# A rounded 128x704 row tile turned by a transposing DMA instead of by TensorE, for 28 of 32 tiles

### What is the reference?

```python
def _quant_input(x):
    s = 127.0 / jnp.clip(jnp.max(jnp.abs(x), axis=-1, keepdims=True), 1e-05, None)
    return jnp.clip(jnp.round(x * s), -128.0, 127.0) / s

def _L0_cond_ref(v, q, W3, b3, W2, b2):
    q_emb = jax.nn.relu(q @ W3 + b3)
    v_sum = jnp.sum(v, axis=1, keepdims=True)
    x = (v.shape[1] * v + v_sum) * q_emb[:, None, :]
    return jax.nn.relu(x @ W2 + b2)

def _L0_ffn_ref(x, w13, w2, norm_w):
    xq = _quant_input(x)
    x1, x3 = jnp.split(jnp.einsum('bsd,fd->bsf', xq, w13), 2, axis=-1)   # 256 -> 2 x 704
    gated = jnp.square(jax.nn.relu(x1)) * x3
    iq = _quant_input(_rmsnorm(gated, norm_w, NORM_EPS))
    return jnp.einsum('bsh,dh->bsd', iq, w2)                              # 704 -> 256

# x is (128, 32, 256), cond_1024 is (128, 128)
return x + _L0_ffn_ref(_L0_cond_ref(x, cond_1024, W3, b3, W2, b2), w13, w2, norm_w)
```

### What was edited?

For tiles 2 to 29 (all that run in the loop among them) PE no longer turns the gated row. SP waits until the row is rounded, and issues a transposing DMA from `gq` to a new SBUF buffer `turned`, between its store of the output and its load of the residual. ACT makes `iqT` out of `turned` instead of PSUM, after a wait that the down product of the buffer's last use is done. Tiles 0, 1, 30 and 31 are turned as before.

```diff
+        turned = sb("turned", [P, 2, TURNS, P], I16)
+        DMA_FROM, DMA_TO = 2, TILES - 2
+        def by_dma(t):
+            return not isinstance(t.i, int) or DMA_FROM <= t.index < DMA_TO
+        def turns_before(t):
+            return t.index + 1 if t.index < DMA_TO else t.index + 1 - (DMA_TO - DMA_FROM)
+        def wait_turned(engine, t):
+            if by_dma(t):
+                engine.wait_ge(turned_ready[t.j], (t.i * (UNROLL // 2) + (t.c // 2 + 1) - DMA_FROM // 2) * 16)
+            else:
+                engine.wait_ge(turn_g_ready, turns_before(t))
...
                     sp.dma_start(out_t[bass.ds(t.index, 1), :, :], y[:, slot(t), :]).then_inc(y_stored[t.j], 16)
+                t = s.ahead(-1)
+                if t.live and by_dma(t):
+                    done(sp, gq_ready, t)
+                    sp.sem_inc(turn_asked, 1)
+                    sp.dma_start_transpose(turned[:, t.j, :, :], gq[:, t.j, :].bitcast(I16)).then_inc(turned_ready[t.j], 16)
                 t = s.ahead(1 - DOWN_BEHIND)
...
-                if s.ahead(-TURN_BEHIND).live and not s.first_is(TILES + 1):
+                if s.ahead(-TURN_BEHIND).live and not s.first_is(TILES + 1) and not by_dma(s.ahead(-TURN_BEHIND)):
                     turn_gated(s.ahead(-TURN_BEHIND))
...
             def leave_turn(t):
-                done(act, turn_g_ready, t)
+                wait_turned(act, t)
+
+                done(act, out_ready, t.ahead(-2))
+                pairs = turned[:, t.j, :, :].rearrange("p k n -> p (k n)") if by_dma(t) else turn_g
                 act.activation(iqT[:, t.j, :, :].rearrange("p (k b) n -> p k b n", b=2),
-                               turn_g.bitcast(I8).rearrange("p (k n b) -> p k b n", k=TURNS, b=2), ACT.Copy).then_inc(iqT_ready, 1)
+                               pairs.bitcast(I8).rearrange("p (k n b) -> p k b n", k=TURNS, b=2), ACT.Copy).then_inc(iqT_ready, 1)
...
-                if t.before(DOWN_BEHIND + 1):
-                    done(dve, turn_g_ready, t.ahead(-2))
+                if not t.before(2):
+                    wait_turned(dve, t.ahead(-2))
```

More of the change, by code:

```diff
@@ L42 @@
 I8 = mybir.dt.int8
+I16 = mybir.dt.int16
 ALU = mybir.AluOpType
@@ L209, in adaln_ffn_kernel @@
         turn_g_ready = sem("turn_g_ready")
+        turned_ready = [sem(f"turned_ready{j}") for j in range(2)]
+        turn_asked = sem("turn_asked")
         iqT_ready = sem("iqT_ready")
```

### What does the profiler show before the change?

The page is one execution under the profiler, slowest core; times in us unless marked ns, Lnnn a source line. Parts: engine busy times, 40 slices in busy tenths (PEclk is TensorE's granted clock), DMA queues, the critical chain, the costliest instruction groups (busy, mean ns, idle before and its releaser), DMA issues.

```text
span 187.5 us, 4184 instructions
## 1 busy us (share of the span) xinstructions
PE 174.4 (93%) x1136; PEld 161.0 (86%) x1136; DVE 145.8 (78%) x339; ACT 139.3 (74%) x265; POOL 121.3 (65%) x234
## 2 busy tenths in 40 slices
PE   4989699599999999999999999999999999999583
PEld 1558588499999999999999999999999999999582
DVE  0548479998888889778977898889888888777761
ACT  2256736888888888888888888888888888888720
POOL 1548568767777777777788777777777665333330
PEclk9999969999999999999999999999999999999969
DMA  6971210012222222222222222222222211123111
GB/s 168 384 267 28 84 56 28 3 62 67 77 84 79 59 84 84 84 84 84 84 84 84 84 82 64 78 60 80 84 66 77 58 56 56 59 58 112 59 58 58
DMA packets 14846, 15.78 MB, mean 84 GB/s; under 512 B 1649, under 2 KB 13810, under 8 KB 14834
## 3 DMA queue, kind: packets, MB, share of 16 engines
q1 hardware_dynamic: 14690, 15.38, 26.4%
q10 hardware_dynamic: 144, 0.26, 0.4%
HBM read 11.44 MB, written 4.19 MB: 83 GB/s over the span
## 4 chain that ended last, share of the span: by engine, by line
PE 77%; ACT 6%; DVE 6%; issue 4%; POOL 3%; DMA 2%; DVEq 0%; POOLq 0%; ACTq 0%
PE ps_x L452 36%; PE ps_out L479 20%; PE ps_h L434 15%; PE ps_turn_g L461 3%; DMA head_sb<-head 2%; DVE g L595 2%; ACT rr L557 2%; ACT r L554 2%; ACT gg L569 1%; ACT iqT L545 1%; PE ps_x L479 1%; POOL zT L368 1%; PE ps_h L479 1%; POOL powers L396 1%; DVE gq L644 1%
## 5 line engine op out<-in xcount | busy, mean ns | idle before, releaser
L452 PE MATMUL ps_x<-w_hi,xqT 128*128 128x352 f32 x256 | 84.3, 331 | 0.2 <-ACT xqT L541 0.2
L452 PE MATMUL ps_x<-w_lo,xqT 128*128 128x352 f32 x256 | 83.0, 326 | 0.0
L452 PEld LDWEIGHTS ps_x<-w_hi,xqT 128*128 128x128 f32 x256 | 49.1, 192 | 1.0 <-ACT xqT L541 0.6
L452 PEld LDWEIGHTS ps_x<-w_lo,xqT 128*128 128x128 f32 x256 | 49.0, 191 | 0.2
L479 PE MATMUL ps_out<-w_hi,iqT 128*128 128x256 f32 x180 | 46.3, 294 | 2.2 <-issue 1.3
L595 DVE SCALAR_TENSOR_TENSOR g<-ps_x,squares,rr 128x704 f32<-128x704 f32 x32 | 30.4, 950 | 21.2 <-ACT rr L557 20.5
L434 PE MATMUL ps_h<-w2c_sb,zT 128*128 128x256 f32 x128 | 35.4, 401 | 3.8 <-DVE squares L620 3.4
L479 PE MATMUL ps_out<-w_lo,iqT 128*128 128x256 f32 x150 | 36.7, 280 | 0.0
L608 DVE CUSTOM_DVE_ANT_0 gg<-gg,normw_squared,floor 128x704 f32<-128x704 f32 x32 | 34.3, 1072 | 2.5 <-POOL normw_squared L379 2.4
L479 PEld LDWEIGHTS ps_out<-w_hi,iqT 128*128 128x128 f32 x180 | 33.9, 188 | 2.5 <-issue 1.4
L644 DVE SCALAR_TENSOR_TENSOR gq<-g,powers,normw_rows 128x512 int8<-128x512 f32 x64 | 32.4, 548 | 2.2 <-POOL powers L396 2.1
(11 more groups left out here) (60 smaller groups left out, 186.9 us busy)
## 6 DMA issues: line engine op xcount, KB each, us to landing
x_res<-x SPq DMA_DIRECT2D x32, 128.0 KB, 2.1
out<-y SPq DMA_DIRECT2D x32, 128.0 KB, 1.7
xT<-x_turned SPq DMA_DIRECT2D x31, 128.0 KB, 2.1
w_raw<-w SPq DMA_DIRECT2D x4, 352.0 KB, 5.2
w_raw<-w SPq DMA_DIRECT2D x1, 768.0 KB, 4.3
normw_rows<-norm_w SPq DMA_DIRECT2D x1, 352.0 KB, 5.9
head_sb<-head SPq DMA_DIRECT2D x1, 321.0 KB, 4.0
w2c_sb<-w_cond ACTq DMA_DIRECT2D x1, 256.0 KB, 4.2
```

Source lines behind the costliest of these rows:

```text
L452: last = pe.matmul(ps[:, bank, 0:HB], xqT[:, t.j, k, :], w[:, part, bank, k, :], start=(n == 0), stop=(n == len(parts) - 1))
```

### What were the times without the change?

| what | value |
|---|---|
| time, median of 3 (range) | 189.0 us (188.77 to 189.3) |
| profiled execution's own time | 189.32 us |
| its span | 187.5 us |
| mean granted TensorE clock | 0.982 |
| PE / PEld busy | 174.4 us (93%) / 161.0 us (86%) |
| DVE / ACT / POOL busy | 145.8 us (78%) / 139.3 us (74%) / 121.3 us (65%) |
| chain that ended last | PE 77%; ACT 6%; DVE 6%; issue 4%; POOL 3%; DMA 2% |
| of the chain, the gated turn (L461) | 3% |
| share of the 16 DMA engines, queue of SP | 26.4% |

### What was expected?

PE was taken to bound the kernel; 28 x 0.14 = 3.9 us off 189.0 gives 185.1 us, and small losses at the ends and to late transfers make it 185.5 us, range 184.3 to 195 us.

### Faster or slower?

Faster: a run takes 0.79% less time than it did.

The changed kernel takes 187.6 us (median of 4, 187.34 to 187.99) against 189.15 us (median of 4, 188.77 to 189.45): the ratio is 0.9921, with a 95% interval of 0.9894 to 0.9947. It is faster by 1.55 us, where 3.5 us had been forecast.

What follows compares the result with a forecast made beforehand.

Steps and rivals of the forecast that it cites:

- TensorE bounds the kernel before: Between 100 and 140 us PE is busy all 40.00 us, DVE 33.69 and ACT 33.59; a step takes 5.00 us.
- The three matmuls cost 0.14 us a step: Three short matmuls, 91.58 to 91.72 us, leave PE's chain in each of 28 steps: 3.9 us in all.
- The next limits are near but not reached: In the steps, DVE's 33.69 us of 40 us means 4.2 us a step, below the new step of 4.86 us.
- 0.4 us aside for the ends and for late transfers: A small part of the gain is lost at the ends and to late transfers: 185.5 instead of 185.1 us.
- The transfer, taken to need 2 to 4 us, fits in the 5.3 us: On SP's queue, 96 KB a step, ready at 93.49 us and read at 98.79; the residual load keeps 2 to 3 us.
- ScalarE's copy out of SBUF costs what the one out of PSUM does, 0.80 us: ACT's copy of the turned row should take 0.80 us from SBUF, as it does from PSUM.
- The strongest way to the other side: Transposing transfer holds SP's queue beyond a step: at 6 us about 217 us; slightly late, about 192 us; slower overall 0.32.

### Why was the prediction right in its direction and wrong in its size?

The main cause of the outcome: taking the three turns off TensorE made its step 0.16 us shorter, from 5.007 to 4.847 us, but the step of the kernel fell only to 4.979 us, because right behind TensorE lay a ring of waits through VectorE, GpSimd and ScalarE that took 9.96 us for two steps. The number that shows it: with the change in place and nothing altered for TensorE or the transfers, cutting ScalarE's copy of the turned row from 0.84 to 0.41 us brought the kernel from 187.6 to 185.33 us and the step in the loop from 4.979 to 4.92 us. And with no transfer and no turn at all it still took 4.926 us a step and 186.52 us.

Point by point:

- **TensorE bounds the kernel before.** Right. Its pace was 5.007 us in every step, and putting 4 us more of VectorE work into 40 us (from 33.69 to 37.69 us busy, by letting GpSimd's product run beside its rounding) did not change that or the time (ratio 1.0023, 0.9978 to 1.0068).
- **The three matmuls cost 0.14 us a step.** Right in kind, slightly small: 0.160 us, shown by the pace of 4.847 us between 40 and 80 us. Taken 28 times that is 4.5 us, if nothing else were in the way.
- **"The next limits are near but not reached", since 33.69 us of VectorE in 40 us is 4.2 us a step.** This is the step that failed. It took the busy time of one engine for the limit that it sets. The limit was the ring: rounding, GpSimd's product, addition and powers, the hidden rounding, the square, the copy, the relu and its square, the gate product, rounding again. No engine on it is busy more than 85% of the time (33.90 of 40 us), and together they took 4.98 us a step, 0.03 us less than TensorE's had been and 0.12 us more than the 4.86 us forecast for the new step. The loop so gained 0.61 us between 46 and 141 us, and 0.99 us came from the seven steps behind it, where less is prepared for later tiles and three of them fell from 5.0 to between 4.50 and 4.76 us. The forecast had put 0.4 us aside for the ends and for late transfers. No transfer was late, and the loss lay in the loop: its 19 steps between 46 and 141 us would have gained an estimated 3.0 us at TensorE's new pace (19 x 0.160 us).
- **The transfer, taken to need 2 to 4 us, fits in the 5.3 us between the rounding and the copy.** Right: it landed in 2.3 us, and the residual's load behind it landed in 2.2 us. With TensorE's turns put back beside the transfers the kernel took 189.41 us against 189.23 (ratio 1.0004). The Trainium skill, "VectorE: DVE Perf Modes", section "The three transpose paths", gives 1309 ns for a 128x128 block turned by the DMA crossbar; three of them one after the other would be an estimated 3.9 us, and here all three landed in 2.3 us.
- **ScalarE's copy out of SBUF costs what the one out of PSUM does, 0.80 us.** Nearly: 0.838 against 0.796 us, worth 0.009 us a step in the loop (4.979 against 4.970 us with the transfer made and the copy reading PSUM), an estimated 0.2 us in all. More was lost to what comes with the transfer otherwise: with the transfer made but its result unread the step was 4.970 us, and 4.926 us without the transfer. That is 0.044 us a step, about 1 us over 24 steps (187.34 against 186.52 us). Why is open. The one difference found, a long peak product of VectorE in one step of four (1.33 instead of 0.94 us), stands in the kernel before too, which has no transfer.
- **The clock was not in the forecast.** Of the 2.0 us between the two profiled spans (187.5 and 185.5 us) 0.9 us lie behind the last gate product, where the granted clock was 0.50 to 0.55 from 178 to 181 us before, and 1.00 up to the last matmul after. The kernel before with one wait of GpSimd moved, profiled at a granted clock of 1.00, had a span of 186.4 us and its last gate product at 175.18 us, 11.2 us ahead of the end, as in the changed kernel; and five other executions of the kernel before itself, at a mean granted clock of 0.999 or 1.0, took 188.19 to 188.31 us, against 187.34 us of the changed kernel at 1.0. So at equal clock the change is worth about 186.4 - 185.5 = 0.9 us, and part of the 1.55 us between the medians is that fewer of the matmuls near the end ran at the lower clock. That the change brings this about was not tested.

The strongest way to the other side, a transfer that takes longer than a step (6 us were put down for it), did not come near: 2.3 us against 4.98. The measured time lies in the range of 184.3 to 195 us, but that width was there for slow transfers and not for the ring, so the hit on it confirms nothing.

### What carries over to other kernels?

An engine that is busy all the time says what the step costs now, not what it would cost with less work on that engine. Before a forecast of the gain, follow the waits of the other engines round until they close, and divide the length of the ring by the steps that it spans; here the three waits stood in the trace of the kernel before, from 60 to 140 us: GpSimd for VectorE 11.9 us and VectorE for ScalarE 11.9 us, each in all 16 steps, and ScalarE for GpSimd 2.0 us, in nine. They closed a ring that lay only 0.03 us a step under TensorE's 5.007 us with the transfer in, and 0.08 us with neither turn nor transfer. And a wait taken away can lengthen the ring, when the two engines that it kept apart then slow each other.

### What did the runs show of the hardware?

- A transposing DMA of 128 rows of 384 two-byte values from SBUF to SBUF holds SP for 1.18 us at its issue (most plain ones 0.33 to 0.42 us), lands in 2.3 to 2.5 us in the changed kernel (single ones took up to 3.9 us in its variants), and brings some 416 packets (26338 - 14690 = 11648 more packets on SP's queue over 28 transfers). While TensorE set the pace the step stayed 5.007 us with all 28 of them beside it.
- VectorE's rounding piece of 128x128, 0.35 us alone, took 0.71 us beside GpSimd's product, whose own mean rose from 0.62 to 0.71 us. Where VectorE's peak product began ahead of GpSimd's addition it took 0.94 us and the addition 1.21 to 1.29 us; where the addition began 0.04 us ahead of it (70.00 against 70.04 us) the addition took 0.62 us and the peak 1.33 us. The one that starts second pays.
- TensorE showed 40.00 of 40.00 us busy both when it set the pace and when it waited in each step; the pace of the starts tells the two apart, and so does the busy time of the weight loads, 38.43 against 37.37 us.
